# Graph attention: rows gathered edge by edge into a DRAM list, and the largest shares of four heads in one operation

**Profiler page.** The page is one execution under the profiler, slowest core; times in us unless marked ns, Lnnn a source line. Parts: engine busy times, 40 slices in busy tenths (PEclk is TensorE's granted clock), DMA queues, the critical chain, the costliest instruction groups (busy, mean ns, idle before and its releaser), DMA issues.

```text
span 8891.2 us, 230732 instructions
## 1 busy us (share of the span) xinstructions
PE 6251.5 (70%) x50562; PEld 5184.4 (58%) x50563; DVE 6169.7 (69%) x25428; ACT 4848.2 (55%) x11854; POOL 6192.8 (70%) x7562
## 2 busy tenths in 40 slices
PE   2466666666599999984666666666647776767675
PEld 2356565555588888873444455554436565656564
DVE  7799833333267676757999999999856666666665
ACT  4133333333245555534777777777647777777775
POOL 0377777777777777735777777777647777777775
PEclk9988888888899999986888888888755555555555
DMA  4232222222233333312222222222422111211124
GB/s 141 52 63 62 62 63 62 63 62 62 61 90 86 86 85 86 85 33 57 55 55 55 55 55 55 55 55 55 47 25 29 29 29 29 29 29 29 29 29 28
DMA packets 990923, 493.64 MB, mean 56 GB/s; under 512 B 830674, under 2 KB 841604, under 8 KB 990276
## 3 DMA queue, kind: packets, MB, share of 16 engines
q0 software_dynamic: 168832, 302.29, 15.6%
q1 hardware_dynamic: 701892, 169.48, 10.5%
q10 hardware_dynamic: 119840, 18.68, 1.3%
HBM read 356.53 MB, written 151.48 MB: 57 GB/s over the span
## 4 chain that ended last, share of the span: by engine, by line
issue 26%; PE 20%; POOL 20%; DVE 14%; DMA 7%; ACT 7%; DVEq 3%; ACTq 1%; POOLq 0%; SPq 0%
POOL z_s L639 13%; POOL arena L689 7%; DMA arena<-table,arena 6%; PE ps_all L961 5%; PE ps_all L971 5%; ACT arena L825 3%; PE ps_all L984 3%; PE ps_all L981 2%; PE ps_all L1069 1%; ACT arena L857 1%; DVE arena L1580 1%; DMA z_s<-arena 1%; PE ps_all L993 1%; DVE arena L1494 1%; DVEq L385 1%
## 5 line engine op out<-in xcount | busy, mean ns | idle before, releaser
L689 POOL DMA_INDIRECT arena<-table,arena x3616 | 3529.0, 976 | 1425.8 <-issue 964.1
L639 POOL DMA_INDIRECT z_s<-arena x1660 | 1591.9, 959 | 849.7 <-issue 479.6
L1093 PE MATMUL ps_all<-arena 128*128 128x132 f32 (+1 forms) x7232 | 1573.8, 386 | 1.8 <-DVE acc L1597 1.8
L1093 PEld LDWEIGHTS ps_all<-arena 128*128 128x128 f32 x7232 | 1396.0, 286 | 2.6 <-issue 2.6
L1069 PE MATMUL ps_all<-ident_b,arena 128*128 128x128 bf16 x3616 | 463.1, 269 | 1321.8 <-DMA arena<-table,arena 1179.3
L825 ACT ACTIVATE arena<-lanes_b,arena 128x128 bf16<-128x128 bf16 x3616 | 1145.0, 386 | 346.0 <-DVE arena L1467 339.3
L1069 PEld LDWEIGHTS ps_all<-ident_b,arena 128*128 128x128 bf16 x3616 | 280.2, 116 | 1492.5 <-issue 834.2
L1494 DVE TENSOR_REDUCE arena<-ps_all 128x2 f32<-128x1024 f32 x904 | 1102.0, 1219 | 37.2 <-PE ps_all L1110 36.3
L849 ACT ACTIVATE arena<-ps_all 28x512 bf16<-28x512 bf16 (+1 forms) x904 | 527.9, 584 | 977.4 <-PE ps_all L1069 976.2
L1110 PE MATMUL ps_all<-arena,pick 128*128 128x512 bf16 x2260 | 918.4, 510 | 20.8 <-DVE arena L1494 20.2
L744 ACT ACTIVATE arena<-ps_all 18x512 f32<-18x512 f32 x415 | 243.3, 586 | 1212.0 <-PE ps_all L948 1191.5
(11 more groups left out here) (259 smaller groups left out, 15531.0 us busy)
## 6 DMA issues: line engine op xcount, KB each, us to landing
arena<-z_s SPq DMA_DIRECT2D x452, 264.0 KB, 2.7
arena<-table,arena POOLq DMA_INDIRECT x3616
arena<-rec_d SPq DMA_DIRECT2D x1660, 10.0 KB
z_s<-arena POOLq DMA_INDIRECT x1660
rec_d<-in_rec ACTq DMA_DIRECT2D x1, 16160.0 KB, 60.3
arena<-ids_d SPq DMA_DIRECT2D x904, 4.0 KB
arena<-pos_d SPq DMA_DIRECT2D x830, 0.5 KB
arena<-pos_d ACTq DMA_DIRECT2D x830, 0.5 KB
```

The source lines that it names most:

```text
L639: pool.indirect_dma_start(z_s, bass.IndirectOffsetOnAxis(ap=slot[:, g.slot(SLOTS), u:u + 1], axis=0), z_out[:, g.slot(SLOTS), u, :], None) ...
L689: pool.indirect_dma_start(g_rows[:, r, u * step + CODE_WORDS:(u + 1) * step], None, tables[n], bass.IndirectOffsetOnAxis(ap=ids[:, r, 0, u ...
L1093: mm = pe.matmul(ps[6][:, 0:out_w], a_hot_f[:, g.slot(4), u, :], g_msg[:, g.slot(4), u * out_w:(u + 1) * out_w], start=(u == 0), stop=(u = ...
```

**Starting point.**

| | before |
|---|---|
| time, median of 3 runs (lowest to highest) | 8896.49 us (8895.46 to 8899.0) |
| the profiled execution: its time, its span | 8894.6 us, 8891.2 us |
| TensorE / weight load busy | 6251.5 us (70%) / 5184.4 us (58%) |
| VectorE busy | 6169.7 us (69%) |
| ScalarE busy | 4848.2 us (55%) |
| GpSimd busy | 6192.8 us (70%) |
| DMA, mean over the span | 493.64 MB, 56 GB/s |

**Computes.**

```python
def _gat_layer(x, src, dst, W, a_src, a_dst, b, heads, ch, concat):
    h = (x @ W).reshape(n, heads, ch)
    alpha_src = jnp.sum(h * a_src, axis=-1)
    alpha_dst = jnp.sum(h * a_dst, axis=-1)
    e = alpha_src[src] + alpha_dst[dst]
    e = jnp.where(e > 0, e, NEG_SLOPE * e)
    alpha = _segment_softmax(e, dst, n)
    msg = h[src] * alpha[:, :, None]
    out = jax.ops.segment_sum(msg, dst, num_segments=n)
...
h = _gat_layer(h, src, dst, W1, a_src1, a_dst1, b1, 4, 32, True)     # first layer
h = _gat_layer(relu(h), src, dst, W2, a_src2, a_dst2, b2, 1, 64, False)  # second layer
```

**Change tried.** GpSimd no longer gathers by group. It takes the edges in their order, in 404 sets of 512, gathers four times 128 rows of each set into one of four staging buffers, and SyncE stores each set to a list in DRAM (one list per layer). ScalarE's queue loads, for each group, the 512 destination ids and the 512 consecutive rows of the list where its edges begin; for each pair of groups it reads from a table how many sets must have been stored, and waits for that count. The semaphores of the sorted-edge writes are merged, two and two. In the first layer the largest shares of all four heads are taken by one reduction over 2048 elements, after all four products.

```diff
+edge_rows = [dram(f"edge_rows{n}", [STORED, row_words(*layer)]) for n, layer in enumerate(LAYERS)]
...
 # SyncE
-                attention_pipeline(sp, 0, load_ids, n, firsts.load)
+                def load_sources(g):
+                    r = g.slot(STAGES)
+                    sp.dma_start(src_ids[:, r], ids_d[0:1, bass.ds(g.at * GE, GE)].rearrange("a (p u) -> (a p) u", u=U)
+                                 ).then_inc(S(f"sources_in_{r}"), 16)
+                def store_set(of):
+                    g = of(STAGES)
+                    if g is not None:
+                        r = g.slot(STAGES)
+                        sp.wait_ge(S(f"staged_{r}"), g.uses(STAGES, 16 * U))
+                        sp.sem_inc(S("sp_go"), 1)
+                        sp.dma_start(edge_rows[n][bass.ds(g.at * GE, GE), :].rearrange("(p u) w -> p (u w)", u=U), row_stage[:, r, 0:U * row]
+                                     ).then_inc(S(f"stored_{g.slot(2)}"), 16)
+                    if of(0) is not None:
+                        load_sources(of(0))
+                    g = of(STAGES + 1)
+                    if g is not None:
+                        sp.wait_ge(S(f"stored_{g.slot(2)}"), g.uses(2, 16))
+                        sp.sem_inc(S(f"rows_known{n}"), 1)
+                pipelined(sp, SETS, STAGES + 1, store_set, n * SETS, unroll=STAGES)
...
 # GpSimd
-                    if g.back(SLOTS).exists():
-                        pool.wait_ge(S("msg_ready"), g.back(SLOTS).done())
-                        pool.wait_ge(S("turned"), g.back(SLOTS).done())
-                    pool.wait_ge(S(f"ids_in_{r}"), g.uses(SLOTS, 16))
+                    if g.back(STAGES).exists():
+                        pool.wait_ge(S(f"rows_known{n}"), (g.at + 1 - STAGES))
+                    pool.wait_ge(S(f"sources_in_{r}"), g.uses(STAGES, 16))
                     for u in range(U):
                         pool.indirect_dma_start(
-                            g_rows[:, r, u * step + CODE_WORDS:(u + 1) * step], None, tables[n],
-                            bass.IndirectOffsetOnAxis(ap=ids[:, r, 0, u:u + 1], axis=0)
-                        ).then_inc(S(f"gathered_{r}"), 16)
-                attention_pipeline(pool, 0, gather_rows, n)
+                            row_stage[:, r, u * row:(u + 1) * row], None, tables[n],
+                            bass.IndirectOffsetOnAxis(ap=src_ids[:, r, u:u + 1], axis=0)
+                        ).then_inc(S(f"staged_{r}"), 16)
+                pipelined(pool, SETS, 0, gather_set, n * SETS, unroll=STAGES)
...
 # ScalarE
+                firsts = Rounds(act, mybir.EngineType.Activation, first_edge, LINEAR, 0, SLOTS + IDS_AHEAD)
+                def load_ids(g):
+                    r = g.slot(SLOTS)
+                    first = firsts.of(g)
+                    if g.back(4).exists():
+                        act.wait_ge(S("a_lane_ready"), g.back(4).done())
+                        act.sem_inc(S("act_go"), 1)
+                        act.wait_ge(S("neg_lane_ready"), g.back(4).done())
+                        act.sem_inc(S("act_go"), 1)
+                    act.dma_start(ids[:, r, 1, :], ids_d[1:2, bass.ds(first, GE)].rearrange("a (p u) -> (a p) u", u=U)
+                                  ).then_inc(S(f"ids_in_{g.slot(4)}"), 16)
+                def load_rows(g):
+                    r = g.slot(SLOTS)
+                    first = firsts.of(g)
+                    if g.back(SLOTS).exists():
+                        act.wait_ge(S("msg_ready"), g.back(SLOTS).done())
+                        act.sem_inc(S("act_go"), 1)
+                    if g.back(4).exists():
+                        act.wait_ge(S("turned"), g.back(4).done())
+                        act.sem_inc(S("act_go"), 1)
+                    if g.off % 2 == 0:
+                        need = act.value_load(sets_needed[0:1, bass.ds(g.at + 1, 1)], min_val=1, max_val=SETS)
+                        act.wait_ge(S(f"rows_known{n}"), need)
+                        act.sem_inc(S("act_go"), 1)
+                    act.dma_start(g_rows[:, r, 0:U * step].rearrange("p (u w) -> p u w", u=U)[:, :, CODE_WORDS:],
+                                  edge_rows[n][bass.ds(first, GE), :].rearrange("(p u) w -> p u w", u=U)
+                                  ).then_inc(S(f"rows_in_{g.slot(4)}"), 16)
...
                 def attend(of):
+                    g = of(-IDS_AHEAD)
+                    if g is not None:
+                        load_ids(g)
+                    g = of(-1)
+                    if g is not None:
+                        load_rows(g)
...
-                attention_pipeline(act, 6, attend, n)
+                attention_pipeline(act, 6, attend, n, firsts.load)
 # TensorE
+                        free = 1 if heads > 1 else 2
+                        if g.back(free).exists():
+                            pe.wait_ge(S("max_taken0"), g.back(free).done())
                         for h in range(heads):
-                            if heads > 1:
-                                if h % 2 == 0 and g.back(1).exists():
-                                    pe.wait_ge(S(f"max_taken{h // 2}"), g.back(1).done())
-                            elif g.back(2).exists():
-                                pe.wait_ge(S("max_taken0"), g.back(2).done())
                             bank = ps[h] if heads > 1 else ps[g.slot(2)]
                             mm = pe.matmul(bank, picks[n][:, h, :], turned[:, g.slot(SLOTS), 1, :], start=True, stop=True)
-                            if h % 2 == 1 or heads == 1:
-                                mm.then_inc(S(f"shown{h // 2}"), 1)
+                        mm.then_inc(S("shown0"), 1)
 # VectorE
-                    for pair in range(heads // 2):
-                        dve.wait_ge(S(f"shown{pair}"), g.done())
-                        dve.tensor_reduce(part_max[:, g.slot(4), 2 * pair:2 * pair + 2],
-                                          ps_all[:, pair * 1024:(pair + 1) * 1024].rearrange("p (h e) -> p h e", h=2),
-                                          op=ALU.max, axis=AX.X).then_inc(S(f"max_taken{pair}"), 1)
-                        yield
+                    dve.wait_ge(S("shown0"), g.done())
+                    dve.tensor_reduce(part_max[:, g.slot(4), 0:heads], ps_all[:, 0:heads * GE].rearrange("p (h e) -> p h e", h=heads),
+                                      op=ALU.max, axis=AX.X).then_inc(S("max_taken0"), 1)
+                    yield
...
                     for part in (shifts, codes, logs, shifts, adds, logs, shifts, codes, logs, shifts, adds, logs,
-                                 large, shifts, large, shifts):
+                                 large, shifts, shifts):
```

More of the change, by code:

```diff
@@ L58 @@
 STORED = LINEAR + GE
+SETS = STORED // GE
+STAGES = 4
+IDS_AHEAD = 3
 BATCHES = [range(n, min(n + 4, NT)) for n in range(0, NT, 4)]
@@ L237, in gnn_kernel @@
         gat_b = [sb("gat_b1", [P, F_HID]), sb("gat_b2", [P, OUT_DIM])]
-        group_tables = sb("group_tables", [64, ROW_GROUPS], I32)
-        bucket_of, first_edge = group_tables[0:1, :], group_tables[32:33, :]
+        group_tables = sb("group_tables", [96, ROW_GROUPS], I32)
+        bucket_of, first_edge, sets_needed = group_tables[0:1, :], group_tables[32:33, :], group_tables[64:65, :]
         src_tables = sb("src_tables", [64, ROW_GROUPS], I32)
@@ L361, in gnn_kernel @@
         g_msg, at = carve(at, [4, U * (F_HID + HEADS)])
+        src_ids, at = carve(at, [STAGES, U], I32)
+        row_stage, at = carve(at, [STAGES, U * row_words(*LAYERS[0])])
         ps_all = ctx.enter_context(nc.psum_tensor("ps_all", [P, 8 * 512], F32))[:, :]
@@ L402, in _ @@
             sp.dma_start(xs, x.rearrange("(t p) f -> p t f", p=P)).then_inc(S("x_in"), 16)
-            for to, ends, name in ((dst_i, ids_in[1:2, :].rearrange("a n -> (a n)"), "dst_in"), (next_i, dst_next, "next_in"), (src_i, src_in, "src_in")):
+            for to, ends, name in ((dst_i, ids_in[1:2, :].rearrange("a n -> (a n)"), "ends_in"), (next_i, dst_next, "ends_in"), (src_i, src_in, "src_in")):
                 for k in range(len(PARTS)):
@@ L503, in _ @@
                              tab[:, 0:NT * row].rearrange("p (t f) -> p t f", f=row)).then_inc(S("table_out"), 16)
[L505 to L512, removed]
-                    if g.back(SLOTS).exists():
-                        sp.wait_ge(S("a_lane_ready"), g.back(SLOTS).done())
-                        sp.sem_inc(S("sp_go"), 1)
[L517 to L522, removed]
-                attention_pipeline(sp, 0, load_ids, n, firsts.load)
+                def load_sources(g):
[7 more added lines that the diff above has]
+                        sp.wait_ge(S(f"staged_{r}"), g.uses(STAGES, 16 * U))
+                        sp.sem_inc(S("sp_go"), 1)
+                        sp.dma_start(edge_rows[n][bass.ds(g.at * GE, GE), :].rearrange("(p u) w -> p (u w)", u=U), row_stage[:, r, 0:U * row]
[7 more added lines that the diff above has]
```

(50 more changed lines are left out.)

**Forecast.** GpSimd's gathers were taken to bound both attention layers, with VectorE close behind in the first. 8896 - 108 (first layer) - 158 (second layer) + 40 (filling the lists) = 8670 us, range 8480 to 8900.

**After the run.** The edit cost 1.1% of the run time.

The changed kernel takes 8999.39 us (median of 6 runs, 8984.19 to 9003.74) against 8896.8 us before (6 runs): the ratio is 1.0113, 95% interval 1.010 to 1.0126. It is slower by about 103 us, and 8670 us with a range of 8480 to 8900 had been forecast.

What follows compares the result with a forecast made beforehand.

Steps and rivals of the forecast that it cites:

- The forecast of the second layer: Second attention layer: gathers freed from group order take a group from 5.05 to 4.70 us, 158 us gained.
- A set of four gathers: GpSimd, second layer: four gathers cost 4.86 us with issue, 1965 us a layer, 4.34 us a group.
- ScalarE's added work: Second layer: two loads a group with register work on ScalarE, estimated without a profile row at 0.6 to 1 us.
- GpSimd bound that layer: Second layer before: four gathers, busy and idle, fill a group's 5.05 us; little waiting for VectorE.
- The 40 us for filling the lists: Start of each attention layer: about four sets stored before the first group, 20 us a layer, 40 us lost.
- The step that failed: First layer: VectorE needs 4.75 us a group, 4.95 taken as reached, 0.24 x 452 = 108 us gained.
- GpSimd did stop being the bound: First layer: 404 sets of 5.07 us, 2050 us a layer, 4.53 us a group, so gathers no longer bound.
- The smaller part of that step: First layer, VectorE: one reduction replaces two of 1219 ns, saving some 150 ns a group.
- The way to slower that the forecast named: Both layers: ScalarE's additions exceed its idle time, TensorE's products unhidden; 5.3 us a group, about 9100 us; slower 0.18.
- 226 of gain forecast: Whole kernel: 108 us gained in the first layer, 158 in the second, 40 given back; 8896 to 8670 us.

**Why the prediction was wrong.**

The main cause of the slower time is the place of VectorE's loop in its program, not any of the work that was changed. In the first attention layer VectorE runs a loop of some 340 instructions, eight groups to a turn, and it has next to no idle time there (945 us busy of 1000 before), so that what holds it up lengthens the layer. Before the change the loop ran without fetching program. The change took a few instructions out ahead of it, the loop moved from instruction 1864 to 1852, and from then on each turn fetched five packets of 8192 bytes and VectorE stood idle for 5.8 us on average at the branch back, where it had stood 1.3 us before: 46.4 us a turn instead of 41.5. The forecast had no term for this, though the kernel before showed it in its second layer (five packets and 4.1 us of such idle time a turn). With nothing but 20 writes to an unused tile put ahead of the loop, the changed kernel took 8757 us instead of 8999, the fetches were gone, and a turn took 41.5 us. With 116 such writes in the kernel before, and nothing of the change, that kernel went from 8895 to 9077 us and fetched five packets a turn. The cause is shown from both sides.

Point by point:

- The forecast of the second layer, that freeing the gathers from the order of the groups takes a group from 5.05 to 4.70 us: the number came out. It took 4.67 us in the steady stretch, and the layer 193.5 us less (158 were forecast). Two terms behind it were off. A set of four gathers was priced at 4.86 us by taking 57 us of GpSimd's idle time as waiting for VectorE; it took 5.06 us, 4.52 us a group instead of 4.34. ScalarE's added work, put at 0.6 to 1 us a group without a row, took 1.28 us of its queue for the two loads and the register loads; ScalarE itself was idle only 1.04 us a group (1.47 before), so part of that work ran beside its operations, and its copy waits for nothing in front of it any more. So the closeness is in part luck, and what holds the group at 4.67 us, above GpSimd's 4.52, is not shown.
- That GpSimd bound that layer: right, more fully than was said. In the kernel before (6800 to 8300 us) the idle times put down to VectorE are the same 0.3 us that lie between any two gathers, so they were not waits (GpSimd's idle times: us in total, times, longest):

```profile
POOL arena L689 <- issue: 304.8, 1000, 0.3
POOL arena L689 <- DVE arena L1580: 57.0, 187, 0.3
```

  Where GpSimd did wait, in the first layer of the kernel before with VectorE's loop moved by 116 writes, the longest wait was 4.8 us (4500 to 6000 us):

```profile
POOL arena L690 <- DVE arena L1583: 168.8, 143, 4.8
```

  So gathers filled the 5.05 us of a group without a wait. With the fetches of the second layer taken away from the kernel before, the kernel took 8896 us (8905 for the kernel before on that chip) and a turn stayed at 40.3 us (40.5), because ScalarE and TensorE then waited longer for gathered rows.
- The 40 us for filling the lists: right. From the first gather to the first reduction 33.6 us pass in the first layer (13.0 before) and 32.1 in the second (12.4 before), 20.6 and 19.7 us more. The first layer began 33 us later because its first gather also came 12 us later: the loop of the stage before it already ends 12 us later by VectorE's branches in the trace, and why is open.
- The step that failed: "VectorE needs 4.75 us ... I take 4.95 us there, 0.24 x 452 = 108 us" of gain in the first layer. It took 5.81 us a group, 246 us more for the layer. 261 us are the fetches, which the forecast put at nothing (2614.7 us against 2354.1 with 20 idle writes). Without them the layer gained 14 us, not 108: VectorE was busy 4.93 us a group there and a group took 5.18 us (5.19 before). GpSimd did stop being the bound, as forecast (its last gather began 306 us before the layer's last reduction, 24 us before the change), but VectorE lay right behind it.
- The smaller part of that step, 150 ns to save by one reduction in place of two, failed as well. One reduction of 2285 ns is indeed 153 ns shorter than two of 1219. But in VectorE's timeline before, the second reduction starts 1.27 us behind the first, and the next cast 1.13 us behind the second, 2.40 us together; after, the cast follows the one reduction by 2.46 us (start, duration, line, operation; first before, where the first cast belongs to the group ahead, then after):

```profile
5030.64 1.22 DVE L1494 TENSOR_REDUCE arena<-ps_all 128x2 f32<-128x1024 f32 x1
5031.77 0.16 DVE L1539 CAST arena<-arena 128x4 bf16<-128x4 f32 x1
...
5034.13 1.22 DVE L1494 TENSOR_REDUCE arena<-ps_all 128x2 f32<-128x1024 f32 x1
...
5035.40 1.22 DVE L1494 TENSOR_REDUCE arena<-ps_all 128x2 f32<-128x1024 f32 x1
```

```profile
5047.34 2.29 DVE L1539 TENSOR_REDUCE arena<-ps_all 128x4 f32<-128x2048 f32 x1
...
5049.80 0.17 DVE L1583 CAST arena<-arena 128x4 bf16<-128x4 f32 x1
```

  The reductions before overlap by some 0.1 us with what follows them, so the saving in duration did not shorten the sequence; that the small operations, which now stand together, wait for each other is a guess that no run tests. With the pairs put back, and the loop where it fetches nothing, the kernel took 8736.5 us, 20 us less than with the merged reduction (8756.9 us).
- The way to slower that the forecast named (ScalarE's new work, and TensorE's products that no longer hide, 5.3 us a group in both layers, 9100 us) has the sign of the result but not its cause: VectorE did not wait for the products (0.0 us before the reduction), and the same work took 8757 us once the loop lay elsewhere.

Put together, in us: 226 of gain forecast, 94 of it not reached in the first layer, 261 of fetches, 36 more gained in the second layer, 13 of later starts beyond the 40. That is the span's growth of 106.

With the fetches out of the way in both loops the changed kernel took 8723 us, 0.9808 (0.9792 to 0.9825) of the kernel before; that is what the change itself was worth, 172 us (the kernel before has fetches in its second layer, but they cost it nothing). Most of it lies in the second layer: its reductions span 2094 us, 209 less than before, those of the first layer 2352.5 us, 16 less.

The Trainium skill, "Runtime: NRT & Kernel Launch", section "Instruction fetch mechanics", says that an engine holds only a small window of its program, fed in order by its own DMA queue, and that a taken branch to a target outside the window makes the engine wait for a fetch. This trace agrees: in the changed kernel's first layer 3.0 us pass between the branch and the register load and 1.9 us between that load and the next instruction (medians of 33 turns); with the 20 idle writes, and no fetches, it is 0.35 and 0.04 us. The same section of the Trainium skill gives 32 KiB in blocks of 16 KiB, 256 instructions, for most engines. Here the packets are of 8192 bytes, and the last section shows that pieces of 256 instructions do not fit these runs.

**What to carry to other kernels.**

Before pricing a change to a long loop, look at the instruction queue in that stretch alone: packets that come with every turn, and idle time that ends with "issue" once a turn, were here the sign of a loop at a bad place in its program, and a change of length ahead of it switched this on or off. When a loop of some hundred instructions grows slower or faster after an edit, move it by a few idle instructions before explaining the edit; undoing one part also moves the loop, and would here have blamed the merged reduction for 263 us that were 20. An engine freed from the order of its consumers is worth what the next bound allows: in the first layer VectorE, busy 4.9 us and at 5.18 us a group with its idle time, left almost nothing of it. And an idle time that the profile puts down to another engine is not yet a wait: where it is as long as every other (0.3 us here), it is the engine's own.

**What the runs showed of the hardware.**

Loops of 333 to 341 instructions on VectorE fetched either nothing or five packets of 8192 bytes in each turn, in all seven kernels, and which of the two followed from where the loop began (instructions as the trace counts them). Of the fourteen loops, seven fetched nothing and began, modulo 128, at 72 (twice), 73, 80 (twice) and 82 (twice); seven fetched and began at 60 (twice), 6, 20, 26, 32 and 34. Modulo 256 the places don't fall into two stretches: those without fetches are 72, 73, 80 and 210, and on both ways round from 72 to 210 lie places with them (134 to 188 on one, 20 and 60 on the other). So a unit of 256 does not fit them, if one stretch of places is free of fetches; 128 does, with 72 to 82 free and 6 to 60 not. Units of 64 or 32 would sort these fourteen places as well, so 128 is not shown to be the unit. How many such pieces the engine holds was not measured by itself.

A fetch that is late costs more than its transfer: in the changed kernel's first layer the engine lost 2.6 us between the branch and the register load (3.0 against 0.35 us), while a packet took 0.3 to 1.0 us on its queue. In the second layer the same standing still cost the kernel before nothing (0.999 without it), since GpSimd's gathers by group set the pace there, with never more than 0.3 us between two of them.
